# Filtered up-and-down sampling, then a gated block, in fp32 on one core: shorter band and mask preparation, 67-column down matrices, an early sigmoid table load, another bank for a bias product

## The diff under test

The down matrices have 67 columns. The band tile holds only the columns that matmuls read: 134 for up (the two halves of the rows in the same columns) and two times 67 for down, so 268 and not 512. The masked products of the 13 pairs of taps are summed by adds in a tree and not by one reduction. The first band is signalled by itself, and TensorE waits for the second where it first uses it. On GpSimd the spread of the bias goes ahead of the tap products, the sums of taps are formed by rows and columns, and the edge masks are made after the units of layer 0. In the tail ScalarE computes a sigmoid, whose result nothing uses, right behind the square root. The norm's exchange and layer 3's bias product go to bank 3, and TensorE waits for one event less before the gated product; ScalarE waits for the bias there.

```diff
-    DOWN_N = W // 2 + 4
+    DOWN_N = W // 2 + 3
...
+        REACH = UP_N + 2 * DOWN_N
+        reach_tap = sb("reach_tap", [P, REACH], I32)
...
+        norm_bank = bank[3]
...
         def _(pool):
+            for k in range(2):
+                lo = UP_N + k * DOWN_N
+                pool.iota(reach_tap[:, lo:lo + DOWN_N], [[-2, DOWN_N]], base=PAD_LO + P * k - 2 * DOWN_AT[k],
+                          channel_multiplier=1).then_inc(reach_index, 1)
+            for half in range(2):
+                pool.wait_ge(reach_index, 2 + half)
+                pool.iota(reach_tap[TILE * half:TILE * half + TILE, 0:UP_N], [[-1, UP_N]],
+                          base=PAD_LO + 1 - UP_AT[half] + P * half, channel_multiplier=2).then_inc(reach_index, 1)
+            pool.wait_ge(reach_index, 4)
...
+            pool.wait_ge(filt_landed, 48)
+            for b in range(1, B):
+                pool.tensor_copy(bias_bc[:, b, :], bias_bc[:, 0, :]).then_inc(bias_spread, 1)
             pool.wait_ge(const_landed, 16 * 13)
             for t in range(9):
                 prep(nc.gpsimd.tensor_scalar(tapped[:, t, :], ...))
             pool.sem_inc(taps_ready, 1)
-            (sums of taps, each one 128x1 add or copy at a time, 8 corrections and the total)
+            taps = dwc[:, :].rearrange("p (r q) -> p r q", q=3)
+            lines = colsum[:, 0:6].rearrange("p (k n) -> p k n", n=3)
+            for k, of in enumerate((lambda n: taps[:, :, n], lambda n: taps[:, n, :])):
+                prep(nc.gpsimd.tensor_tensor(lines[:, k, :], of(0), of(1), ALU.add))
+                prep(nc.gpsimd.tensor_tensor(lines[:, k, :], lines[:, k, :], of(2), ALU.add))
+            for k in range(2):
+                prep(nc.gpsimd.tensor_scalar(corr_o[:, 2 * k:2 * k + 2], lines[:, k, 0:3:2], col_o[:, 1:2], -1.0,
+                                             ALU.mult, ALU.mult))
+                prep(nc.gpsimd.tensor_scalar(corr_o[:, 4 + 2 * k:6 + 2 * k], taps[:, 2 * k, 0:3:2], col_o[:, 1:2],
+                                             None, ALU.mult))
...
             pool.sem_inc(corr_ready, 1)
-            (edge masks; spread of the bias)
...
             by_rank(pool, separable, general)
+            (edge masks)
...
         def up_rows / up_cols:
-                                        band[rows, 0, at:at + UP_N], ...
+                                        band[rows, 0, 0:UP_N], ...
         def down:
-                                          band[:, a, UP + k * P + at:UP + k * P + at + DOWN_N],
+                                          band[:, a, UP_N + k * DOWN_N:UP_N + (k + 1) * DOWN_N],
         def z_top(i, c):
+                    if isinstance(u, int) and u == 0 and i == 0 and c == 0:
+                        pe.wait_ge(bands_ready, 2)
...
-                nc.tensor.matmul(spare[:, 0:2], swap[:, :], mv[:, :], start=True,
+                nc.tensor.matmul(norm_bank[:, 0:2], swap[:, :], mv[:, :], start=True,
-                            mm = nc.tensor.matmul(spare[:, 8 + o:9 + o], wbd3[:, o, :], ln2ab[:, 1:2],
+                            mm = nc.tensor.matmul(norm_bank[:, 8 + o:9 + o], wbd3[:, o, :], ln2ab[:, 1:2],
-                            pe.wait_ge(w3_ready, 4 * b)
+                            pe.wait_ge(w3_ready, 4 * b - 1)
...
                 nc.scalar.activation(lnt[:, 4:5], lnt[:, 3:4], ACT.Sqrt).then_inc(std_ready, 1)
+                nc.scalar.activation(attn_warm[:, :], col[:, SCAB:SCAB + 1], ACT.Sigmoid)
             def ffn_block(b, j):
+                if j == 0:
+                    act.wait_ge(w3_ready, b * 4 + 4)
...
-            dve.wait_ge(tap_index, 12)
+            dve.wait_ge(reach_index, 4)
             for a in range(2):
-                for lo, hi, f in ((0, UP, 0), (UP, BAND, 1)):
+                for lo, hi, f in ((0, UP_N, 0), (UP_N, REACH, 1)):
                     for t in range(PAIRS):
-                        ins = nc.vector.tensor_scalar(masked[:, t, lo:hi], tap_of[:, lo:hi], float(t), ...)
+                        ins = nc.vector.tensor_scalar(masked[:, t, lo:hi], reach_tap[:, lo:hi], float(t), ...)
                     prep(ins)
-                prep(nc.vector.tensor_reduce(band[:, a, :], masked[:, :, :].rearrange("p t o -> p o t"),
-                                             AX.X, ALU.add))
-            dve.sem_inc(bands_ready, 1)
+                for n in (6, 3):
+                    prep(nc.vector.tensor_tensor(masked[:, 0:n, :], masked[:, 0:n, :], masked[:, n:2 * n, :], ALU.add))
+                nc.vector.tensor_tensor(masked[:, 0, :], masked[:, 0, :], masked[:, 1, :], ALU.add)
+                prep(nc.vector.tensor_tensor(masked[:, 2, :], masked[:, 2, :], masked[:, 12, :], ALU.add))
+                prep(nc.vector.tensor_tensor(band[:, a, :], masked[:, 0, :], masked[:, 2, :], ALU.add))
+                dve.sem_inc(bands_ready, 1)
```

More of the change, by code:

```diff
@@ L97, in build @@
         split = sb("split", [P, 2, 2 * PART_ROWS, W + 2], F32R)
-        masked = gate[:, 0:PAIRS * BAND].rearrange("p (t o) -> p t o", t=PAIRS)
+        masked = gate[:, 0:PAIRS * REACH].rearrange("p (t o) -> p t o", t=PAIRS)
         t_out = sb("t_out", [P, 2, 2, N])
@@ L103, in build @@
         tapped = gate[:, PAIRS * BAND:PAIRS * BAND + 9 * P].rearrange("p (t o) -> p t o", t=9)
-        band = t_out[:, :, :, :].rearrange("p a b n -> p (a b n)")[:, 0:2 * BAND].rearrange(
+        band = t_out[:, :, :, :].rearrange("p a b n -> p (a b n)")[:, 0:2 * REACH].rearrange(
             "p (a o) -> p a o", a=2)
@@ L188, in build @@
         attn = sb("attn", [P, 1])
+        attn_warm = sb("attn_warm", [P, 1])
         filt_landed = sem("filt_landed")
@@ L194, in build @@
         tap_index = sem("tap_index")
+        reach_index = sem("reach_index")
         dve_prep = sem("dve_prep")
@@ L552, in _ @@
             prep(nc.gpsimd.tensor_tensor(swap[:, :], swap[:, :], corr[:, :], ALU.add))
+            pool.wait_ge(filt_landed, 48)
+            for b in range(1, B):
+                pool.tensor_copy(bias_bc[:, b, :], bias_bc[:, 0, :]).then_inc(bias_spread, 1)
+            if B > 1:
+                pool.wait_ge(bias_spread, B - 1)
             pool.wait_ge(const_landed, 16 * 13)
@@ L557, in _ @@
             pool.sem_inc(taps_ready, 1)
[L559 to L566, removed]
@@ L567, in _ @@
-            prep(nc.gpsimd.tensor_scalar(corr_o[:, 0:4], corr_o[:, 0:4], -1.0, None, ALU.mult))
+            taps = dwc[:, :].rearrange("p (r q) -> p r q", q=3)
[3 more added lines that the diff above has]
+                prep(nc.gpsimd.tensor_tensor(lines[:, k, :], lines[:, k, :], of(2), ALU.add))
@@ L568, in _ @@
+            for k in range(2):
[3 more added lines that the diff above has]
+                                             None, ALU.mult))
             for at in (32, 64):
                 prep(nc.gpsimd.tensor_copy(corr_o[:, at:at + 8], corr_o[:, 0:8]))
-            sum_taps(range(9))
@@ L572, in _ @@
-            prep(nc.gpsimd.tensor_tensor(col_o[:, 2:3], colsum[:, 0:1], col_o[:, 1:2], ALU.mult))
-            prep(nc.gpsimd.tensor_tensor(col_o[:, 2:3], col_o[:, 2:3], col_o[:, 0:1], ALU.add))
+            prep(nc.gpsimd.tensor_tensor(colsum[:, 6:7], lines[:, 0, 0:1], lines[:, 0, 1:2], ALU.add))
+            prep(nc.gpsimd.tensor_tensor(colsum[:, 6:7], colsum[:, 6:7], lines[:, 0, 2:3], ALU.add))
+            prep(nc.gpsimd.tensor_scalar(col_o[:, 2:3], colsum[:, 6:7], col_o[:, 1:2], col_o[:, 0:1],
+                                         ALU.mult, ALU.add))
@@ L574, in _ @@
             pool.sem_inc(corr_ready, 1)
[L576 to L592, removed]
             bias_flat = bias_bc[:, :, :].rearrange("p b c -> p (b c)")
@@ L620, in _, with where @@
             by_rank(pool, separable, general)
+            def where(dst, n):
+                return nc.gpsimd.tensor_scalar(dst, part_of[:, 0:1] if dst.shape[-1] == 1 else part_of[:, :],
+                                               float(n), None, ALU.is_equal)
+            prep(where(edge_top[:, :], 0))
+            prep(where(edge_bottom[:, :], 1))
+            for dst, corners in ((edge_top, (4, 5)), (edge_bottom, (6, 7))):
+                for at, n in zip((0, W - 1), corners):
+                    prep(where(colsum[:, 7:8], n))
+                    prep(nc.gpsimd.tensor_tensor(dst[:, at:at + 1], dst[:, at:at + 1], colsum[:, 7:8], ALU.add))
+            for r in range(BLOCK_ROWS):
+                for s in range(2):
+                    prep(where(edge_cols[:, r, s:s + 1], 2 + s))
             pool.memset(split[:, :, :, 0:W + 2:W + 1].bitcast(F32), 0.0).then_inc(pads_zeroed, 1)
@@ L668, in up_rows @@
                 return nc.tensor.matmul(X_BANKS[i][:, m * UP + at:m * UP + at + UP_N], biased[rows, slot, 2 * i + m, :],
-                                        band[rows, 0, at:at + UP_N], start=(m == 0 and half == 0),
+                                        band[rows, 0, 0:UP_N], start=(m == 0 and half == 0),
                                         stop=(half == 1), skip_group_check=True)
```

(20 more changed lines are left out.)

## The program it belongs to

```python
# x: (16, 64, 128, 128) fp32
# layer 0, on each of the 16 * 64 images
y = x + bias
y = repeat(y, 2 on both axes); y = conv_same(y, up_filter)       # 12 x 12 taps, 256 x 256
y = where(y >= 0, y, 0.2 * y) * sqrt(2)
y = conv_same(y, dn_filter); x = mean over 2 x 2                 # back to 128 x 128
# layer 1, on each of the 16 batches
y = dwconv3(pw(ln2d(x, ln1_w, ln1_b), pw1), dw_w, dw_b)          # 64 -> 128 channels
y = y[:, :64] * y[:, 64:]
y = y * sigmoid(pw(mean(y), sca_w, sca_b))
x = x + beta1 * pw(y, pw2)
y = pw(ln2d(x, ln2_w, ln2_b), pw3); y = y[:, :64] * y[:, 64:]
out = x + beta2 * pw(y, pw4)
```

## Where the time went without the edit

| | |
|---|---|
| three timed runs | 4174.68, 4172.43, 4174.08 us |
| profiled execution, its time and its span | 4172.07 us, 4170.2 us |
| TensorE matmuls busy | 4007.3 us (96%) |
| VectorE, ScalarE, GpSimd busy | 2624.5, 2442.8, 1407.3 us |
| granted TensorE clock, mean | 0.99 |
| share of the chain that ended last, TensorE | 81% |
| down matmuls (L683), share of that chain | 19% |
| ScalarE table loads in the tails (L1060, L1106) | 1283 ns each |
| GpSimd, spread of the bias (L590, 33.30 us) | 3.79 us |
| GpSimd, idle before the first tap product (L555, 9.57 us) | 3.39 us |
| a VectorE add of 128x288 (L1151) | 0.46 us |

### Profiler output for the unedited kernel

The page is one execution under the profiler, slowest core; times in us unless marked ns, Lnnn a source line. Parts: engine busy times, 40 slices in busy tenths (PEclk is TensorE's granted clock), DMA queues, the critical chain, the costliest instruction groups (busy, mean ns, idle before and its releaser), DMA issues.

```text
span 4170.2 us, 129992 instructions
## 1 busy us (share of the span) xinstructions
PE 4007.3 (96%) x49344; PEld 3124.1 (75%) x49344; DVE 2624.5 (63%) x4568; ACT 2442.8 (59%) x3783; POOL 1407.3 (34%) x1125
## 2 busy tenths in 40 slices
PE   5999999999999998999999999999999999999995
PEld 5999999999999996666666666666666666666662
DVE  7566666666666665666666666666666666666666
ACT  3767777776777763364564564564564564564564
POOL 3111111111111113354454454454454454454441
PEclk8999999999999998999999999999999999999999
DMA  1354444444444445744544544544544544544532
GB/s 51 88 132 133 131 131 133 129 133 130 132 132 130 133 129 119 159 107 94 142 106 94 141 106 94 141 106 94 141 106 94 140 106 95 140 106 96 139 84 71
DMA packets 366305, 486.35 MB, mean 117 GB/s; under 512 B 30048, under 2 KB 292448, under 8 KB 341600
## 3 DMA queue, kind: packets, MB, share of 16 engines
q1 hardware_dynamic: 362928, 484.73, 47.1%
q10 hardware_dynamic: 3248, 0.24, 0.1%
HBM read 350.65 MB, written 134.22 MB: 116 GB/s over the span
## 4 chain that ended last, share of the span: by engine, by line
PE 81%; DVE 9%; issue 6%; ACT 4%; DMA 0%; DVEq 0%; POOL 0%; ACTq 0%; SPq 0%; POOLq 0%
PE bank L869 19%; PE bank L683 19%; PE bank L675 12%; PE bank L852 11%; PE bank L668 6%; PE bank L888 5%; PE bank L906 4%; PE bank L897 3%; DVE gate L1453 2%; DVE split L1413 2%; ACT t_gate L1055 1%; ACT t_gate L1078 1%; PE bank L858 1%; DVE t_out L1465 1%; DVE gate L1424 1%
## 5 line engine op out<-in xcount | busy, mean ns | idle before, releaser
L869 PE MATMUL bank<-split,w_hi 128*128 128x512 f32 x4608 | 1210.5, 408 | 0.0
L634 POOL TENSOR_TENSOR split<-rawc,split 64x640 fp32r<-64x640 f32 (+1 forms) x512 | 785.4, 1534 | 822.9 <-DVE split L1413 784.4
L869 PEld LDWEIGHTS bank<-split,w_hi 128*128 128x128 f32 x4608 | 834.9, 190 | 189.9 <-issue 19.6
L1229 DVE TENSOR_TENSOR gate<-gate,bank 128x512 f32<-128x512 f32 x1024 | 635.2, 682 | 529.0 <-ACT gate L999 528.8
L1055 ACT ACTIVATE t_gate<-bank,col_o 64x512 f32<-64x512 f32 x512 | 350.2, 684 | 926.7 <-PE bank L869 922.2
L1424 DVE SCALAR_TENSOR_TENSOR gate<-bank,col_o,t_gate 64x512 f32<-64x512 f32 x512 | 380.6, 743 | 798.5 <-ACT t_gate L1055 740.3
L683 PE MATMUL bank<-t_out,gate 128*64 128x68 f32 x24576 | 800.4, 225 | 2.8 <-DVE gate L1229 1.3
L683 PEld LDWEIGHTS bank<-t_out,gate 128*64 128x64 f32 x24576 | 763.7, 137 | 35.8 <-DVE gate L1229 2.4
L675 PE MATMUL bank<-t_out,res 64*128 64x134 f32 x8192 | 772.7, 278 | 0.0
L675 PEld LDWEIGHTS bank<-t_out,res 64*128 64x128 f32 x8192 | 722.2, 187 | 18.4 <-issue 0.2
L601 POOL TENSOR_TENSOR res<-res,rawc 128x512 f32<-128x512 f32 x256 | 266.2, 1040 | 1262.7 <-PE bank L668 1254.3
(11 more groups left out here) (141 smaller groups left out, 3198.4 us busy)
## 6 DMA issues: line engine op xcount, KB each, us to landing
rawc<-l_out SPq DMA_DIRECT2D x192, 576.0 KB, 7.5
res<-in_x SPq DMA_DIRECT2D x256, 256.0 KB, 3.0
l_out<-res SPq DMA_DIRECT2D x256, 256.0 KB, 2.3
stage<-l_out SPq DMA_DIRECT2D x512, 128.0 KB, 2.9
res<-l_out SPq DMA_DIRECT2D x128, 512.0 KB, 7.0
out_y<-t_out SPq DMA_DIRECT2D x256, 256.0 KB, 3.1
rawc<-l_out SPq DMA_DIRECT2D x64, 544.0 KB, 7.1
stage<-in_L_conv_pw_w ACTq DMA_DIRECT2D x4, 32.0 KB, 3.2
```

Source lines behind the costliest of these rows:

```text
L634: pool.tensor_tensor(low, rawc[lanes, slot, half * HALF_ROWS + lo:half * HALF_ROWS + hi, :], low, ALU.subtract).then_inc(split_done, 1)
L869: mm = nc.tensor.matmul(acc[:, :], w_hi[:, t, :], window(slice(0, P), i % 2, t), start=False, stop=(t == 8), skip_group_check=True)
L1229: nc.vector.tensor_tensor(zc, zc, Z_BANKS[2 * i + c][:, :], ALU.max).then_inc(z_ready, 1)
```

## Forecast, written ahead of the run

The prediction took TensorE, 96% busy, to set the time. Preparation 24, columns 4 and tails 23 summed to 51 us saved, giving 4123 us, 8 times in 10 between 4108 and 4140.

## Timing with the edit

Change in run time: -0.82%.

The changed kernel takes 4140.02 us (median of 4 runs, 4138.37 to 4141.72); the kernel before takes 4174.38 (median of 4). The ratio is 0.9918, with a 95% interval of 0.9902 to 0.9934. That is 34.4 us faster, where 51 were forecast; the time is at the upper end of the range and 0.02 us outside it.

A forecast was written before the change was run, and what follows sets the result against it.

The forecast's parts named there:

- the preparation: Before layer 0: smaller masks, adds and GpSimd sums let TensorE start at about 26 us, not 49.78; 24 us saved.
- the bias's new bank: In the tails: of TensorE's 13.8 us wait for the bias nearly all goes, 12 us.
- the columns: Down matmuls of layer 0: one column of 68 is at most 12 us over 256 phases; counted as 4 us.
- the tails: TensorE's waits there for scaled weights, 17.3 us, and bias, 13.8 us, shrink; together 23 us saved.
- the early sigmoid table load: In the tails: the 1.28 us table load leaves the path to the scaled weights, leaving room for about 13 us.
- The price of the load in mid-tail: In the tails: the moved table load delays ScalarE in mid-tail, about 2 us taken off the gain.
- The doubt: Down matmuls: up pairs, twice as wide, take 113.5 ns against 64.5, so a part of the time is not columns.
- The slower side that was named: Down matmuls: 67 columns begun at odd places cost each pair 8 ns more, 98 us, time 4225 us; slower 0.03.

## Looking back

### Why the prediction was wrong

The direction was right, the preparation saved most of what was forecast for it, and the bias's new bank about all. The sum of 51 us was 24 for the preparation, 4 for the columns and 23 for the tails; the change brought 34.4 us. Most of the gap lies in one term, the early sigmoid table load: it brought nothing, because the operation that it was to release, VectorE's scaling of weights by the attention, ended when an operation of GpSimd ended, however early it began. With GpSimd made to wait until that scaling was done, the kernel took 4126.5 us and not 4140.0.

- **The early table load: 13 us forecast, less about 2, and nothing came.** The step that failed: TensorE waited 17.3 us for the weights that VectorE scales by the attention, VectorE sat idle 20.6 us for the attention, so the load taken off that path was counted as gained. The attention did come earlier, and VectorE's idle time fell to 9.8 us. But the scaling then began just after GpSimd had started its low split of the convolution's input, a subtraction of 64x640, and went on until that operation ended: 1266 ns in the mean where it had been 754, and in each of the 15 batches with a split beside it the scaling ended 0.08 to 0.09 us after GpSimd's, before the change and after it. When GpSimd waited until the scaling was done, with VectorE's order unchanged, the scaling took 282 ns and TensorE's wait fell from 14.1 us to 1.1. With the early sigmoid taken out of the change the kernel took 4139.2, so the load's new place had brought nothing. The chain of waits named the releaser rightly; the forecast took the duration of the released operation as its own. The trace of before showed that it was not: the same scaling took 754 ns in the mean and 0.29 us in the last batch, which has no split of GpSimd beside it.

```profile
4077.19 0.29 DVE L1487 TENSOR_SCALAR wbd_b<-wbd,attn 128x128 f32<-128x128 f32 x1 [1.36 <-ACT attn L1106]
```

  The Trainium skill states this in "SBUF — State Buffer", section "Who interferes with whom": VectorE and GpSimd share a pair of ports, a scaling by one value per row may take it, and the one that issues second is blocked until the first is done. The traces agree, with 282 ns alone and a median of 1432 ns behind GpSimd. Two details stay open: 0.08 us behind GpSimd is less than the scaling takes alone, and VectorE also waits where its row begins 0.03 us ahead of GpSimd's, as the next point shows.
- **The price of the load in mid-tail: 2 us forecast, 5.2 to 6.1 measured.** It is worked out twice from single traces of 15 batches, each time from a kernel with the early sigmoid and one without: the wait for the scaled weights that the early load saved, less the time that the batches gained. With GpSimd made to wait in both, 8.2 us less waiting gained 3.0; without, 3.0 us less waiting and the batches took 3.1 more. The load stands in ScalarE's program order behind the square root, 1.28 us ahead of the next chunk's norm. 2.4 us of the price show as waits of TensorE for the weights of the gated product, which both kernels with the early sigmoid have in these batches and neither of the others; where the rest goes was not settled. So even without GpSimd's overlap the early load gains 3 to 4 us, not 13.
  Those weights are held in the same way. VectorE scales them by the norm in every batch, and that takes 1244 ns in the mean before the change and 1180 after it, for 128x128 again. The slow ones run beside a subtraction of GpSimd and end about 0.08 us behind it; the others take 0.27 to 0.29 us. Before the change this stood in front of the bias, too. No run moved it, so what it is worth stays open. In the changed kernel:

```profile
2081.68 1.39 DVE L1533 TENSOR_SCALAR w_rows_b<-w_rows,ln2ab 128x128 f32<-128x128 f32 x1
2081.71 1.29 POOL L660 TENSOR_TENSOR part<-res,part 128x512 fp32r<-128x512 f32 x1 [11.34 <-ACT part L1088]
```

- **The bias's new bank: 12 us forecast, and about 12 came.** Without the early sigmoid the 15 batches take 13.4 us less than before the change, and the part behind them 1.5 more. With the early sigmoid but the old bank the kernel takes 4181.0 us, 41 more than with the new one: VectorE finishes the bias 58.3 us behind the scaling by the attention where it was 56.8, and TensorE waits 35.6 us for it. So beside the early load the new bank is worth more than was forecast, because it also hides that delay.
- **The preparation: 24 us forecast, 19.1 measured.** TensorE starts at 30.69 us where 26 were forecast. The band was right enough (22.2 us for the first, forecast 20.5). The mis-sized terms are GpSimd's, and they put the products with its matrices at 27.14 us, not 22 (the forecast's own terms, 27.19 less 6.5 for the sums and plus 0.4 for the spread of the bias, give 21.1): its bias spread and the new index tables let the tap products start at 11.77 us instead of 9.57; these took 8.55 us instead of 7.28; and the sums of taps, forecast at 3.5 us, ran from 20.51 to 27.04, thirteen operations of 0.2 to 0.7 us each. An add on one column took 0.32 us there and 0.19 before the change; VectorE was at its masks then and at its reduction before, and no run tells whether that is the reason. Last, the first two bias adds took 4.18 us together and not 2.13, beside VectorE's long adds, which took 3.58 us there and 2.91 when GpSimd was at the tap products. The same section of the Trainium skill says that an operation of VectorE with two inputs in SBUF contends with GpSimd's reads; these rows do not speak against it, and no run here tests it.
- **One column less: 4 us forecast, 1.6 measured.** The doubt was right that a part of the time of a pair (3.12 us for 48 pairs, 65 ns; the forecast had 64.5) is not columns, but how much was a guess. With 74 columns the layer took 51.2 us more than with 67. If a column beyond the bend costs the 0.85 ns that an up pair's 113.5 ns for 134 columns allow, then 4.17 ns a pair are five of the seven columns, and the bend lies near 69: an estimate. Between 67 and 68 columns a pair differs by 0.13 ns; narrower matrices were not run.
- **The slower side that was named**, 67 columns at odd places costing 8 ns a pair, did not come: 96 take 3.11 us.

The kernel without the early sigmoid checks the other parts. In its trace the start gains 18.5 us, layer 0 1.7, the stretch to the first attention product 0.2 and the batches 13.4, and the end loses 1.5: 32.3 us by the traces, and 34.9 us by the medians.

### What to carry to other kernels

Before a wait is counted as gained, read how long the released operation takes and what runs beside it: one that is longer than the same operation elsewhere may be held by another engine, and then it can be held again however early it starts. In this kernel a scaling on VectorE was held by an operation of GpSimd twice in a batch. Putting the short VectorE operation on TensorE's path ahead of GpSimd's long one gained 13.6 us, although GpSimd then had to wait. And when a load or a computation moves off one path, price the place where it lands by the order of that engine: here it delayed a bias, and only the new bank kept most of that from TensorE.

### What the runs showed of the hardware that was not expected

- A VectorE scaling of 128x128 took 282 ns alone and 1432 ns in the median when a GpSimd subtraction of 64x640 had begun before it; it ended 0.08 to 0.09 us after that subtraction in each of the 15 batches where both ran, in the kernel before, in the changed one and in the one without the early sigmoid.
- Down matmuls of 64 output rows took 3.12, 3.11 and 3.31 us for 96 with 68, 67 and 74 columns: nearly the same at 67 and 68, and 51.2 us more over the layer at 74.
- A table load in the kernel without the early sigmoid ended 0.02 us before the sigmoid began, and began 0.01 us after the operation before it: 1.28 us was its whole price on ScalarE there.
